# Value products of an attention pass: 128 stationary columns, one head's values among zeros, in place of 32

## The edit

The value products of the 16 full tiles of a group take a stationary operand of 128 columns: the 32 columns of one head at its place, zeros in the other 96. Each product then writes all 128 partitions of `pO`, and the accumulation of a group starts with its first tile alone. Values are loaded into `vs`, which lies over the weight buffer of the next stage; GpSimd sets `vz` to zero once for each of two buffers, and copies the four heads' values of each batch into strips among zeros. In a strip of 11 slots the heads lie at slots 0, 6, 9 and 4, so that a window of four slots holds one head at the wanted place. The tile of the last keys comes from an operand of its own, `vr`. `ln` and `exr` give up their own memory to make room. The first copy of a batch is waited for by its first value product.

```diff
-        vq = sb("vq", [128, 2, 5, NHD, HP], BF16)
+        vs = wi_r[:, :, :].bitcast(BF16).rearrange("p k (m h d) -> p k m h d", m=4, d=HP)
+        vr = sb("vr", [128, 2, NHD, HP], BF16)
+        AT, STRIP = (0, 6, 9, 4), 11
+        vz = sb("vz", [128, 2, 4, HG, STRIP, HP], BF16)
...
-        exr, prr = sb("exr", [128, W]), sb("prr", [128, W], BF16)
+        exr, prr = wo_r[:, :, :].rearrange("p a d -> p (a d)")[:, 0:W], sb("prr", [128, W], BF16)
...
+            def apart(b, i, k):
+                if b < 2:
+                    pool.memset(vz[:, k, :, :, :, :], 0.0).then_inc(s_z, 1)
+                    pool.wait_ge(s_z, b + 1)
+                pool.wait_ge(s_iv[k], i * 80 + 80)
+                pool.wait_ge(s["AVg"], at(b, HG, -HG))
+                pool.wait_ge(s["Rv"], at(b, HG, -HG))
+                heads = vs[:, k, :, :, :].rearrange("p m (g j) d -> p m g j d", j=4)
+                for j in range(4):
+                    ins = pool.tensor_copy(vz[:, k, :, :, AT[j], 0:HD], heads[:, :, :, j, 0:HD])
+                ins.then_inc(s["vz"], 1)
+
             def body(b, i, k, last):
...
                 blocks(pool, kt[:, k, :, :, 0:QR], qk[:, k, HG:2 * HG, QM:S], mask).then_inc(s["kt"], 1)
+                apart(b, i, k)
                 pool.wait_ge(s["qa"], at(b, HG, HG))
                 blocks(pool, qr[:, k, :, :, :], qk[:, k, 0:HG, QM:S], mask).then_inc(s["qr"], 1)
...
                 if n == 0:
-                    pe.wait_ge(s_iv[k], i * 80 + 80)
+                    pe.wait_ge(s["vz"], at(b, 1, 1))
...
                     if m < 4:
-                        ins = pe.matmul(pO[HP * j:HP * j + HP, :], vq[:, k, m, 4 * g + j, :], probs,
-                                        start=(m == 0), stop=False, skip_group_check=True)
+                        ins = pe.matmul(pO[:, :], vz[:, k, m, g, AT[j] - j:AT[j] - j + 4, :].rearrange("p j e -> p (j e)"),
+                                        probs, start=(m == 0 and j == 0), stop=False, skip_group_check=True)
                     else:
-                        pe.matmul(pO[:, :], vq[:, k, m, 4 * g:4 * g + 4, :].rearrange("p j e -> p (j e)"), probs,
+                        pe.matmul(pO[:, :], vr[:, k, 4 * g:4 * g + 4, :].rearrange("p j e -> p (j e)"), probs,
                                   start=False, stop=True, skip_group_check=True).then_inc(s["AVg"], 1)
...
-                        ins = pe.matmul(pR[HP * j:HP * j + HP, RO:RO + QR], vq[:, k, m, 4 * g + j, :], prr[:, c:c + QR],
+                        mine = vz[:, k, m, g, AT[j], :] if m < 4 else vr[:, k, 4 * g + j, :]
+                        ins = pe.matmul(pR[HP * j:HP * j + HP, RO:RO + QR], mine, prr[:, c:c + QR],
```

More of the change, by code:

```diff
@@ L1790, in tile_of, with attention_heads @@
     return g, r // 4, r % 4
-def attention_heads(nc, scratch, K, O):
+def attention_heads(nc, scratch, K, O, wi_r, wo_r):
     v = nc.vector
@@ L1971, in attention_heads @@
         mask = sb("mask", [128, 4], BF16)
-        vq = sb("vq", [128, 2, 5, NHD, HP], BF16)
+        vs = wi_r[:, :, :].bitcast(BF16).rearrange("p k (m h d) -> p k m h d", m=4, d=HP)
+        vr = sb("vr", [128, 2, NHD, HP], BF16)
+        AT, STRIP = (0, 6, 9, 4), 11
+        vz = sb("vz", [128, 2, 4, HG, STRIP, HP], BF16)
         stt = sb("stt", [128, NB, 2, NS_])
-        ln, r1 = sb("ln", [128, NB, NS_]), sb("r1", [128, NS_])
+        r1 = sb("r1", [128, NS_])
         A = sb("A", [128, HG, 5, 4, HP], BF16)
@@ L1987, in attention_heads @@
         s_iv = [sem(f"s_iv{k}") for k in range(2)]
-        s = {n: sem("q_" + n) for n in ("A", "T", "qa", "kt", "qr", "S", "E", "P", "AV", "AVg", "ev", "R", "Er", "Pr", "Rv",
+        s_z = sem("s_z")
+        s = {n: sem("q_" + n) for n in ("A", "T", "qa", "kt", "qr", "vz", "S", "E", "P", "AV", "AVg", "ev", "R", "Er", "Pr", "Rv",
                                         "rev", "om")}
@@ L2017, in load_v @@
                 sp.sem_inc(s_go, 1)
-                sp.dma_start(vq[:, k, 0:4, :, :].rearrange("p m h d -> p m (h d)"),
+                sp.dma_start(vs[:, k, :, :, :].rearrange("p m h d -> p m (h d)"),
                              scratch["vq"][b, 0:QM, :].rearrange("(m p) c -> p m c", p=128)).then_inc(s_iv[k], 16)
@@ L2021, in load_v @@
                 for j in range(4):
-                    sp.dma_start(vq[HP * j:HP * j + QR, k, 4, :, :].rearrange("p (g j) d -> p g j d", j=4)[:, :, j, :],
+                    sp.dma_start(vr[HP * j:HP * j + QR, k, :, :].rearrange("p (g j) d -> p g j d", j=4)[:, :, j, :],
                                  rest[:, :, j, :]).then_inc(s_iv[k], 16)
@@ L2039, in _ @@
         def _(pool):
-            for n in ("kt", "qr"):
+            for n in ("kt", "qr", "vz"):
                 pool.sem_inc(s[n], CREDIT)
-            pool.memset(vq[:, :, 4, :, :], 0.0).then_inc(s_i, 1)
+            pool.memset(vr[:, :, :, :], 0.0).then_inc(s_i, 1)
             pool.memset(A[:, :, :, :, :], 0.0).then_inc(s_i, 1)
@@ L2164, in _ @@
             act.wait_ge(s_st, 16)
-            nc.scalar.activation(ln[:, :, :], stt[:, :, 1, :], ACT.Ln, scale=K["sc"][:, 6:7]).then_inc(s_ln, 1)
+            nc.scalar.activation(stt[:, :, 1, :], stt[:, :, 1, :], ACT.Ln, scale=K["sc"][:, 6:7]).then_inc(s_ln, 1)
             def body(b, i, k, last):
@@ L2190, in constants @@
                 flat = A[:, :, :, :, :].rearrange("p g t j e -> p (g t j) e")
-                a1 = ln[:, bass.ds(b, 1), :].rearrange("p a q -> p (a q)")
+                a1 = stt[:, b, 0, :]
                 dve.wait_ge(s["R"], at(b, HG, -HG))
@@ L2221, in _ @@
             dve.wait_ge(s_ln, 1)
-            v.tensor_tensor(ln[:, :, :], stt[:, :, 0, :], ln[:, :, :], ALU.subtract).then_inc(s_a, 1)
+            v.tensor_tensor(stt[:, :, 0, :], stt[:, :, 0, :], stt[:, :, 1, :], ALU.subtract).then_inc(s_a, 1)
             dve.wait_ge(s_a, 1)
-            v.tensor_scalar(ln[:, :, :], ln[:, :, :], K["csi"][:, 0:1], None, ALU.mult).then_inc(s_a, 1)
+            v.tensor_scalar(stt[:, :, 0, :], stt[:, :, 0, :], K["csi"][:, 0:1], None, ALU.mult).then_inc(s_a, 1)
             dve.wait_ge(s_a, 2)
@@ L2904, in trunk @@
             O = O_held.enter_context(nc.sbuf_tensor("hn_o", [128, NB, HG, S], F32))
-            attention_heads(nc, scratch, K, O)
+            attention_heads(nc, scratch, K, O, wi_r, wo_r)
             switch_experts(nc, O, O_held, keep, ident, wi_r, wo_r, K, b_proj, h2, ln_w, w_router, wi, wo,
```

## What the kernel has to compute

```python
attn = jnp.einsum('bhnd,bhmd->bhnm', fake_quant(q), fake_quant(k)) * scale
attn = jax.nn.softmax(attn, axis=-1)
out = jnp.einsum('bhnm,bhmd->bhnd', fake_quant(attn), fake_quant(v))
```

## The kernel as it stood

| what | value |
|---|---|
| three runs | 4454.25, 4459.27, 4460.81 us (median 4459.27) |
| span of the profiled execution | 4458.1 us (no separate time of that execution is recorded) |
| TensorE matmul busy | 3675.2 us, 82% of the span |
| VectorE busy | 3363.8 us, 75% |
| ScalarE busy | 2559.3 us, 57% |
| GpSimd busy | 1780.8 us, 40% |
| first and last start of the value products of 32 columns (L2101) | 3204.2 and 3655.4 us |
| exponential of a step, L2171, 272 times | mean 1463 ns |
| rounding of a step, L2240, 272 times | mean 960 ns |

### Its profile

The page is one execution under the profiler, slowest core; times in us unless marked ns, Lnnn a source line. Parts: engine busy times, 40 slices in busy tenths (PEclk is TensorE's granted clock), DMA queues, the critical chain, the costliest instruction groups (busy, mean ns, idle before and its releaser), DMA issues. The chain is left out here.

```text
span 4458.1 us, 70637 instructions
## 1 busy us (share of the span) xinstructions
PE 3675.2 (82%) x23540; PEld 2797.3 (63%) x23540; DVE 3363.8 (75%) x6250; ACT 2559.3 (57%) x5049; POOL 1780.8 (40%) x2209
## 2 busy tenths in 40 slices
PE   0069999999399999999997778888799975559999
PEld 0049999998399999999996521111122224459999
DVE  7948888888477777777776779999777766645555
ACT  4645555554244444444444689999788874424433
POOL 5757777777133333333331012222200003534443
PEclk9999999999699999999997665555555555569999
DMA  4335455544422122222221380000111122334442
GB/s 115 100 96 144 141 139 143 138 131 124 113 85 85 62 80 91 90 90 90 88 80 53 113 333 27 30 24 24 40 44 38 45 54 63 100 101 125 131 121 82
DMA packets 263866, 420.44 MB, mean 94 GB/s; under 512 B 45467, under 2 KB 206987, under 8 KB 252655
## 3 DMA queue, kind: packets, MB, share of 16 engines
q1 hardware_dynamic: 242094, 390.70, 28.5%
q0 software_dynamic: 20480, 25.87, 1.9%
q10 hardware_dynamic: 1024, 0.54, 0.0%
HBM read 318.57 MB, written 107.48 MB: 96 GB/s over the span
## 5 line engine op out<-in xcount | busy, mean ns | idle before, releaser
L1101 POOL TENSOR_TENSOR c_ap<-c_ac,c_ap 128x420 fp32r<-128x420 f32 x340 | 406.2, 1195 | 762.0 <-ACT c_ap L1260 762.0
L726 PE MATMUL b_pA<-ab_woutT,b_ys 128*105 128x192 f32 x3840 | 689.7, 327 | 1.3 <-ACT b_ho L646 0.4
L726 PEld LDWEIGHTS b_pA<-ab_woutT,b_ys 128*105 128x105 f32 x3840 | 610.8, 171 | 12.3 <-ACT b_ho L646 3.9
L564 POOL TENSOR_TENSOR b_ys<-b_hs,b_cb 128x525 f32<-128x525 f32 x384 | 507.1, 1321 | 222.1 <-DVE b_hs L791 179.9
L1947 DVE TENSOR_REDUCE g_raw<-g_pS 128x1 f32<-128x525 f32 x816 | 549.5, 703 | 31.2 <-PE g_pS L1902 29.9
L1923 ACT ACTIVATE g_pS<-g_pS,g_stt 128x525 f32<-128x525 f32 x816 | 553.6, 775 | 19.6 <-POOL g_stt L1876 18.7
L1902 PE MATMUL g_pS<-g_qk 16*128 16x262 bf16 (+1 forms) x1536 | 461.3, 408 | 94.0 <-ACT g_pS L1923 34.0
L791 DVE TENSOR_TENSOR_SCAN b_hs<-b_ae,b_pB 128x525 f32<-128x525 f32 x384 | 479.1, 1248 | 41.2 <-ACT b_ae L665 7.3
L1260 ACT ACTIVATE c_ap<-c_ac 128x420 fp32r<-128x420 f32 x340 | 189.3, 557 | 557.0 <-DVE c_ac L1427 555.3
L1169 PE MATMUL c_pD<-cw_wd,c_ap 128*105 128x192 f32 x4080 | 440.4, 257 | 27.1 <-POOL c_ap L1101 27.1
L1169 PEld LDWEIGHTS c_pD<-cw_wd,c_ap 128*105 128x105 f32 x4080 | 425.6, 172 | 51.5 <-POOL c_ap L1101 38.6
(11 more groups left out here) (387 smaller groups left out, 7991.4 us busy)
## 6 DMA issues: line engine op xcount, KB each, us to landing
b_cb<-dram_ct SPq DMA_DIRECT2D x64, 1050.0 KB, 5.8
c_wb<-dram_wt SPq DMA_DIRECT2D x60, 840.0 KB, 9.7
b_cb<-dram_ct SPq DMA_DIRECT2D x64, 525.0 KB
dram_slots<-g_empty SPq DMA_DIRECT2D x32, 772.0 KB, 20.2
c_wb<-dram_wt SPq DMA_DIRECT2D x20, 1050.0 KB, 6.4
o_xr<-dram_slots SPq DMA_DIRECT2D x64, 258.0 KB, 4.9
dram_qk<-f_qk SPq DMA_DIRECT2D x16, 787.5 KB
g_qk<-dram_qk SPq DMA_DIRECT2D x16, 787.5 KB, 4.6
```

Source lines behind the costliest of these rows:

```text
L564: pool.tensor_tensor(ys[:, u % RING, :], hs[:, u % RING, :], cb[:, g % 3, u % GU, :], ALU.mult).then_inc(s["ys"], 1)
L726: ins = pe.matmul(into, ys[:, u % RING, t * TP:(t + 1) * TP], woutT[:, u % NU, :], start=(u == 0 and t % 2 == 0), stop=(u % NU == NU - 1), ...
L1101: nc.gpsimd.tensor_tensor(ap[LO][:, r, :], ac[:, r, :], ap[HI][:, r, :].bitcast(F32), ALU.subtract)\
```

## Measured

The edit saved 0.97% of the run time.

The kernel after takes 4414.8 us (median of four runs, 4408.14 to 4427.39) against 4459.5 us: a ratio of 0.9903, 95% interval 0.9886 to 0.9921, 44.7 us less. The two profiled spans, 4458.1 and 4416.6 us, differ by 41.5 us. All of that lies in the attention pass: from the first to the last exponential it takes 411.6 us (3199.0 to 3610.6) in place of 453.5 us (3199.4 to 3652.9), 41.9 us less.

The account below looks back on a forecast made before the run. The prediction took ScalarE to bound the attention pass once the clock rose: about 410 us in place of 452, minus 42 plus 5 at the start, minus 37 us, giving 4422 us, range 4396 to 4490 us.

Parts of the forecast that it names:

- That the clock would rise and hold for most of the pass: Attention pass: wide value products lift TensorE's granted clock from 0.50 through most of it.
- about 410 us for the pass: Attention pass limited by ScalarE: 1.35 us a step, 48 rest exponentials and some pO waits, in place of 452 us.
- 37 us of net gain: Whole kernel: minus 42 us in the attention pass plus 5 us at the start.
- some pO waits: Attention pass: ScalarE's waits around copies of pO, counted within the about 410 us, given no size of their own.
- Why it would rise: TensorE: products that filled the array had clock 1.00 at 57% busy, narrow ones 0.50 at 91%.
- Where the gain would lie: Attention pass: a step waits about 0.3 us for TensorE, largely around copies of pO and the rest products.
- 0.97 us for a step at 1.00: TensorE's attention step at 2.4 GHz: three value products 0.7 us plus score group 0.27 us.
- GpSimd's part: GpSimd's copies, some 2 us a batch, hidden behind a whole batch; first zeroing delays the start by perhaps 5 us.
- The expected 5 us at the start: Start of the kernel: GpSimd's first zeroing delays it by perhaps 5 us.
- The strongest way to the other side: Attention pass: clock stays 0.50, 1.93 us a step, pass 615 us, kernel 4622 us; slower overall had chance 0.24.
- The clock that alternates: Attention pass: clock switches between 0.50 and 1.00, kernel near 4480 us; no chance of its own.

## Review

### Why the prediction was right, and where its reason was not

**The cause.** The kernel became 44.7 us faster because TensorE's granted clock rose from 0.50 to 1.00 in most of the attention pass, and with it the pieces of TensorE's work for which ScalarE had to wait, most of them behind the copies of pO after each group of heads, became about half as long. With the same buffers and copies but the value products back at 32 columns beside each other, the clock was 0.50 and the time 4463.57 us, no gain. With products of 32 columns put one after another, the clock was 1.00 and the time 4409.19 us in one run.

**That the clock would rise and hold for most of the pass: right.** The granted clock was 1.00 in long stretches and 0.50 in some 54 of 412 us. The forecast of about 410 us for the pass, limited by ScalarE, compares with 411.6 us, and 37 us of net gain with 44.7 us. That the sum for the pass came out so close is in part luck. Steps of 1.35 us and the rest exponentials make 384 us, which is what ScalarE was busy; the other 25 us were put down to "some pO waits" without a working. ScalarE's waits within the pass were 25.1 us (22.0 for TensorE, 3.1 for VectorE), but about 13 of the 22.0 us fell into the 54 us at 0.50.

**Why it would rise: the reason given did not hold.** The prediction argued that products that fill the array (96 to 128 rows and columns in the stretch that it cites) had had 1.00 and narrow ones 0.50, so that width would lift it. Products of 32 columns in a row also got 1.00, and products of 64 columns, where two of a step's three share the array (three took 0.99 us, three wide ones in a row 1.39 us, both at 0.50), got 0.50 and made the kernel 2.2% slower (4557.7 us). In these runs the clock followed whether all three value products of a step had to run one after another, not how wide they were. Why products in a row lift the clock, and what separates 64 columns from the others inside TensorE, is not shown.

**Where the gain would lie: right, but not through the step.** The prediction said that ScalarE waited about 0.3 us a step for TensorE, largely around the copies of pO and the rest products. ScalarE's waits for TensorE sum to 73.3 us before, 0.27 us a step, and to 29.1 us after. The prediction's 0.97 us for a step at 1.00 was sized 0.11 us too low: it is 1.08 us (three value products 0.75 in place of 0.70 us, scores 0.33 in place of 0.27 us), against 1.09 us in the kernel before at 0.50. So TensorE's step, under ScalarE's 1.35 us in both kernels, gained nothing. The pieces after a copy of pO that already ran one after another gained, 1.29 to 0.67 us where they were read, and one wait of 1.35 us at such a place went to nothing.

**GpSimd's part: right as far as the runs resolve it.** Four copies of 659 ns are 2.6 us a batch, where the prediction had some 2 us. The kernel with wide products but without zeros and copies took 4413.24 us, not distinguishable from 4414.8 us, so no cost of the copies is seen. The expected 5 us at the start showed as one rounding of 4.76 us in place of 0.96 us during the zeroing, and 3.1 us of waiting for VectorE.

**The strongest way to the other side: priced right for a step, but it didn't come.** A step at 0.50 was put at 1.93 us; where the clock did fall, from 3287 to 3311 us, it was 1.93 us. ScalarE was busy 97% of the time at 1.00 and 69% of the 54 us at 0.50, from which these 54 us cost an estimated 15 us. The clock that alternates, put near 4480 us without a working, came in this mild form. The product form that left the clock low for the whole pass, 64 columns, lost 98 us.

### What to carry to other kernels

Packing small products side by side can leave TensorE at half clock while its busy share reads 90%, as in this pass. Before packing or unpacking, write down the step at each clock and compare it with the engine that feeds on it, and look for the pieces that aren't packed: they gain from the clock even where the packed ones don't. Here the change paid because the unpacked step at full clock, 1.08 us, stayed below ScalarE's 1.35 us. A half-way form can be worse than both: with 64 columns the clock stayed low and the step rose to 1.53 us.

### What the runs showed of the hardware that was not expected

The granted clock depended on how products of one size were placed: 32 columns beside each other 0.50, the same in a row 1.00, 64 columns 0.50, 128 columns 1.00. At 0.50 three products of 128 columns in a row took 1.39 us and three of 32 columns side by side 0.54 us, a ratio of 2.6. For three products of 32 columns in separate column groups the Trainium skill, "TensorE: Matmul & The Clock Gate", section "Measured speedup vs the span model", gives a speedup of 2.38 times. The trace agrees in kind.

Before the clock fell at 3287 us, TensorE had waited 1.03 us for a copy of pO. These are windows of 2 us of the kernel after (columns as above):

```profile
3284.00:3286.00 2.00, 0.85 (x6) 0.35 (x7) 2.00 (x4) 2.00 (x3) 0.00 (x0) 1.00 0.30 77
3286.00:3288.00 2.00, 2.00 (x16) 0.82 (x15) 2.00 (x4) 1.12 (x3) 0.00 (x0) 0.78 0.44 131
3288.00:3290.00 2.00, 2.00 (x7) 0.39 (x6) 1.66 (x4) 1.51 (x2) 0.31 (x1) 0.50 0.02 1
...
3318.00:3320.00 2.00, 0.77 (x5) 0.10 (x3) 2.00 (x4) 2.00 (x3) 0.48 (x1) 1.00 0.18 29
```

TensorE is busy 0.85 of 2 us and the clock is down 2 us later. The fall at 3543 us came after such a stretch too (0.74 us busy of 2 from 3540 us, with a wait of 1.06 us), but a like wait of 1.07 us at 3318 to 3320 us did not bring the clock down. Why two did and another not is left open.

GpSimd's zeroing of 4224 bf16 elements per partition (3.6 us) held one rounding on VectorE for 4.76 us; a rounding takes 0.96 us, and without zeros and copies the longest took 1.22 us. The Trainium skill, "GPSIMD Engine Reference", section "Specifications", states that GpSimd shares its SBUF interfaces with VectorE and that some VectorE instructions contend there. The trace agrees in that the rounding was held up while GpSimd zeroed; whether this rounding is of the kinds that the page names is not shown.
